# Reordering the lead-in of the first attention in a two-layer adaLN kernel

## The diff under test

The modulation columns move behind the transposes and take a bank of the other pool; their part of the modulation weights is loaded first, by itself, and the rest behind the first activations. More zero matmuls run ahead of the transposes and of the key projection, none ahead of the modulation columns. The first queries leave PSUM by VectorE; the key copies of the first tile go around them. `consts` is loaded for 15 rows only, on a tile that GpSimd has cleared, and the mask has a semaphore of its own. The modulation matmuls move into the second tile and make all 128 rows at once, so the gates are worked out on 128 partitions, in six steps spread over the third tile, without the trip of the rows through DRAM. The weight splits, output and expert scaling move within the list. In the expert layer GpSimd's gated residual waits for VectorE's `y_low`.

```diff
+CONSTS = TB * BANDS + 3
-        self.keep = {"MC": 13 * BANK, "HT": 38 * BANK, "M": 4 * BANK, "KB": 2 * BANK, "K": 2 * BANK, "Q": BANK,
+        self.keep = {"HT": (22 if causal else 38) * BANK, "M": 4 * BANK, "KB": (5 if causal else 2) * BANK, "K": 2 * BANK, "Q": BANK,
...
-                if k[0] == 0 and not att.causal:
+                if k[0] == 0:
                     sh["clock"].keep(pe, pv, att.keep["HT"])
...
-        if kind == "Q":
+        if kind == "Q" and k[0]:                              # ScalarE
...
+        if kind == "Q" and k[0] == 0:                         # VectorE
+            slot = self.slot(kind, *k)
+            slot.wait_ready(dve)
+            wait_all(dve, w["hot_ready"])
+            nc.vector.tensor_scalar(qs[:, 0, :], slot.bank, w["q_rows"][:, 0:1], None, ALU.add).then_inc(slot.read, 1)
...
-        pool.wait_ge(sem["h_ready"], 1)
+        pool.wait_ge(sem["y_low_ready"], 1)
         nc.gpsimd.tensor_tensor(self.gh[:, :, :], self.h[:, :, :], spread(mods[:, 2, :]), ALU.mult)\
...
-    early = [("HT", 0), ("HT", 1), ("KB", 0), ("KB", 1), ("QB", 0), ("QB", 1), ("K", 0)]
-    a_keys, c_keys = ([("KE", 0, i) for i in range(att.per)] for att in (L0, L1))
+    turned = [("HT", 0), ("HT", 1)]
+    halves = [(kind, half) for kind in ("KB", "QB") for half in range(len(HALVES))]
+    first = lambda att: [("K", 0), ("KE", 0, 0), ("Q", 0)] + [("KE", 0, i) for i in range(1, att.per)]
     between = {
-        (0, 1): [("Q", 1), ("HIGH", 0), ("LOW", 0)], (0, 2): [("K", 1), ("KE", 1, 0), ("KE", 1, 1)],
-        (0, 3): [("KE", 1, 2), ("KE", 1, 3), ("MOD", 1), ("HIGH", 1), ("LOW", 1)], (0, 5): [("MOD", 2), ("HIGH", 2), ("LOW", 2)],
-        (0, 7): [("MOD", 3), ("HIGH", 3), ("LOW", 3)], (0, 9): [("V", 0)], (0, 10): [("GATES", 0)], (2, 1): [("WO", 0)],
-        (2, 4): [("W3", 0, 0)], (2, 7): [("W3", 0, 1)], (2, 10): [("W3", 1, 0)],
-        (3, 1): [("W3", 1, 1)], (3, 4): [("W3", 2, 0)], (3, 7): [("W3", 2, 1)]}
-    a_tasks = L0.tasks([("MC", 0)] + early + [("Q", 0)] + a_keys + [("MOD", 0)], between)
+        (0, 2): [("Q", 1)], (0, 4): [("K", 1)], (0, 9): [("V", 0)],
+        (1, 3): [("MOD", 0)], (1, 4): [("MOD", 1)], (1, 9): [("MOD", 2)], (1, 10): [("MOD", 3)],
+        (3, 0): [("WO", 0)], (3, 11): [("W3", 2, 1)]}
+    for n in range(4):
+        between.setdefault((0, 5 + n), []).append(("KE", 1, n))
+    for e, n in enumerate((5, 9, 10, 11)):
+        between.setdefault((0, n), []).extend([("HIGH", e), ("LOW", e)])
+    for n in range(6):
+        between.setdefault((2, 2 * n), []).append(("GATES", n))
+    for n in range(5):
+        between.setdefault((3, 2 + 2 * n), []).append(("W3", n // 2, n % 2))
+    a_tasks = L0.tasks(turned + [("MC", 0)] + halves + first(L0), between)
...
-                            (a["hot"][:, :], i["a_hot"]), (sh["consts"][:, :, :], i["a_consts"]),
-                             (sh["mask"][:, S - P:S], i["mask"])):
+            sp.wait_ge(ready["consts_zeros"], 1)
+            for dst, src in ((places_raw, i["a_places"]), (sh["consts"][0:CONSTS, :, :], i["a_consts"]),
+                             (a["q_rows"][:, :], i["a_q_rows"]), (a["hot"][:, :], i["a_hot"])):
                 sp.dma_start(dst, src).then_inc(loaded["places"], 16)
+            sp.dma_start(sh["mask"][:, S - P:S], i["mask"]).then_inc(loaded["mask"], 16)
...
-                    pool.dma_start(modrows_dram.rearrange("(a n) -> a n", a=1), rows.rearrange("p n k d -> p (n k d)"))\
-                        .then_inc(modrows_stored, 16)
-                    pool.wait_ge(modrows_stored, 16)
-                    pool.dma_start(mods[:, :, :, :].rearrange("p n k d -> p (n k d)"), row(modrows_dram))\
-                        .then_inc(loaded["mods"], 16)
+                    n = k[0]
+                    scales, gates, signs = mods[:, :, 1, :], mods[:, :, 2, :], sign[:, :, :]
+                    if n == 0:
+                        for task in range(4):
+                            Slot(slots, "a", "MOD", task).wait_read(pool)
+                        nc.gpsimd.tensor_scalar(scales, scales, 1.0, None, ALU.add).then_inc(ready["mods"], 1)
+                    if n == 1:
+                        steps.then(nc.gpsimd.tensor_scalar(signs, gates, 0.0, 2.0, ALU.is_ge, ALU.mult))
...
+            act.dma_start(wmod[:, 0, 0:2 * D], i["wmod0"][:, 0:2 * D]).then_inc(loaded["wmod_first"], 16)
             for dst, src in ((cT[:, 0, :], i["c0T"]), (cT[:, 1, :], i["c1T"])):
                 act.dma_start(dst, src).then_inc(loaded["c"], 16)
-            for n in range(2):
-                act.dma_start(wmod[:, n, :], i[f"wmod{n}"]).then_inc(loaded[f"wmod{n}"], 16)
...
+            act.dma_start(wmod[:, 0, 2 * D:], i["wmod0"][:, 2 * D:]).then_inc(loaded["wmod0"], 16)
+            act.dma_start(wmod[:, 1, :], i["wmod1"]).then_inc(loaded["wmod1"], 16)
...
-                        last = nc.tensor.matmul(slot.bank[0:1, 0:3 * D], csilu[:, n, 0:1],
+                        last = nc.tensor.matmul(slot.bank[:, 0:3 * D], csilu[:, n, 0:1].broadcast_to([P, P]),
```

More of the change, by code:

```diff
@@ L1140, in adaln_two_layers @@
     L0, L1 = Attention("a", 16, True), Attention("c", 8, False)
-    early = [("HT", 0), ("HT", 1), ("KB", 0), ("KB", 1), ("QB", 0), ("QB", 1), ("K", 0)]
-    a_keys, c_keys = ([("KE", 0, i) for i in range(att.per)] for att in (L0, L1))
+    turned = [("HT", 0), ("HT", 1)]
+    halves = [(kind, half) for kind in ("KB", "QB") for half in range(len(HALVES))]
+    first = lambda att: [("K", 0), ("KE", 0, 0), ("Q", 0)] + [("KE", 0, i) for i in range(1, att.per)]
     between = {
-        (0, 1): [("Q", 1), ("HIGH", 0), ("LOW", 0)], (0, 2): [("K", 1), ("KE", 1, 0), ("KE", 1, 1)],
-        (0, 3): [("KE", 1, 2), ("KE", 1, 3), ("MOD", 1), ("HIGH", 1), ("LOW", 1)], (0, 5): [("MOD", 2), ("HIGH", 2), ("LOW", 2)],
-        (0, 7): [("MOD", 3), ("HIGH", 3), ("LOW", 3)], (0, 9): [("V", 0)], (0, 10): [("GATES", 0)], (2, 1): [("WO", 0)],
-        (2, 4): [("W3", 0, 0)], (2, 7): [("W3", 0, 1)], (2, 10): [("W3", 1, 0)],
-        (3, 1): [("W3", 1, 1)], (3, 4): [("W3", 2, 0)], (3, 7): [("W3", 2, 1)]}
-    a_tasks = L0.tasks([("MC", 0)] + early + [("Q", 0)] + a_keys + [("MOD", 0)], between)
+        (0, 2): [("Q", 1)], (0, 4): [("K", 1)], (0, 9): [("V", 0)],
[10 more added lines that the diff above has]
+    a_tasks = L0.tasks(turned + [("MC", 0)] + halves + first(L0), between)
     a_tasks += [("P1", 0), ("P1", 1), ("P2", 0), ("P2", 1)]
-    c_tasks = L1.tasks(early + [("Q", 0)] + c_keys,
+    c_tasks = L1.tasks(turned + halves + first(L1),
                        {(0, 1): [("K", 1), ("KE", 1, 0), ("KE", 1, 1), ("Q", 1)], (0, 4): [("V", 0)]})
@@ L1184, in adaln_two_layers @@
         slots = [Slots(banks[:, 0:S_BANKS, :], sem("scores_ready"), [sem(f"scores{n}_read") for n in range(S_BANKS)],
-                       ("KB", "S", "GU", "GV", "TR"), layers),
+                       ("MC", "KB", "S", "GU", "GV", "TR"), layers),
                  Slots(banks[:, 6:8, :], sem("misc_ready"), [sem(f"misc{n}_read") for n in range(2)],
-                       ("MC", "MOD", "HT", "QB", "Q", "K", "V", "M", "OT", "P1", "P2", "XT", "DN"), layers)]
+                       ("MOD", "HT", "QB", "Q", "K", "V", "M", "OT", "P1", "P2", "XT", "DN"), layers)]
         X = sb("X", [P, TB, D])
@@ L1203, in adaln_two_layers @@
         mods = sb("mods", [P, 4, 3, D])
-        modrows_dram = nc.dram_tensor("modrows_dram", (12 * D,), F32).ap()
         cT, csilu = sb("cT", [P, 2, 1]), sb("csilu", [P, 2, 1])
         loaded = {n: sem(f"{n}_loaded") for n in
-                  ("x", "c", "wmod0", "wmod1", "first", "places", "second", "small", "w12_first",
-                   "w12_second", "w3", "raw", "c_first", "c_second", "mods")}
+                  ("x", "c", "wmod_first", "mask", "wmod0", "wmod1", "first", "places", "second", "small", "w12_first",
+                   "w12_second", "w3", "raw", "c_first", "c_second")}
         ready = {n: sem(f"{n}_ready") for n in
-                 ("silu", "a_places", "c_places", "a_scaled", "c_scaled", "modrows", "wo", "x_biased", "fold",
-                  "a_zeros", "c_zeros", "mask_zeros", "c_heads", "raw_zeros", "high",
+                 ("silu", "a_places", "c_places", "a_scaled", "c_scaled", "mods", "wo", "x_biased", "fold",
+                  "a_zeros", "c_zeros", "mask_zeros", "consts_zeros", "c_heads", "raw_zeros", "high",
                   "low", "w3", "wd")}
-        ln_chain, mod_chain, modrows_stored = sem("ln_chain"), sem("mod_chain"), sem("modrows_stored")
+        ln_chain, mod_chain = sem("ln_chain"), sem("mod_chain")
         out_chain = sem("out_chain")
@@ L1225, in adaln_two_layers @@
         c["heads"] = sb("c_heads", [P, 8, 2, 2, L1.dk + 1])
-        sign = c["heads"][0:1, :, :, :, :].rearrange("p r a t c -> p (r a t c)")[:, 0:4 * D]\
+        sign = c["heads"][:, :, :, :, :].rearrange("p r a t c -> p (r a t c)")[:, 0:4 * D]\
             .rearrange("p (n d) -> p n d", n=4)
@@ L1262, in adaln_two_layers @@
```

(53 more changed lines are left out.)

## The program it belongs to

```python
mod = (silu(L0_c) @ L0_wmod).reshape(8, 6, 1, 128)            # sa, ca, ga, sb, cb, gb
ga, gb = ((2 * (g >= 0) - 1) * maximum(abs(g), 0.25) for g in (ga, gb))
h = layernorm(x) * (1 + ca) + sa
x = x + ga * causal_alibi_attention(h, W_qkv, b_qkv, W_out, b_out)     # 16 heads of 8
h = layernorm(x) * (1 + cb) + sb
x = x + gb * moe(h, ...)                                       # RMS norm, 8 experts of 352, top 2, adds its input
# second layer: the same frame, other weights
h = layernorm(x) * (1 + ca) + sa
x = x + ga * attention(layernorm(h) * gamma + beta, ...)       # 8 heads of 16
x = x + gb * fp4_mlp(layernorm(x) * (1 + cb) + sb, ...)        # blockwise FP4 quantized
```

## Baseline

| | before |
|---|---|
| median of 3 runs | 266.93 us |
| profiled execution, its own time | 266.4 us |
| span of its slowest core | 264.7 us |
| TensorE busy | 234.1 us (88%) |
| VectorE / ScalarE / GpSimd busy | 151.6 / 110.1 / 64.5 us |
| chain that ended last: TensorE / VectorE / ScalarE / GpSimd | 62% / 14% / 9% / 5% |

### Profiler output for the unedited kernel

One profiled execution on the slowest core, in us unless ns is written; L12 is line 12 of the kernel. 1 busy time (PEld: TensorE's weight loads), 2 busy tenths in 40 slices (PEclk: granted clock), 3 DMA queues, 4 the chain that ended last, 5 costly groups with the idle time before them and its releaser, 6 DMA issues.

```text
span 264.7 us, 3564 instructions; the slowest of 8 cores (255.2 to 264.7 us)
## 1 busy us (share of the span) xinstructions
PE 234.1 (88%) x1166; PEld 144.6 (55%) x1166; DVE 151.6 (57%) x472; ACT 110.1 (42%) x207; POOL 64.5 (24%) x76
## 2 busy tenths in 40 slices
PE   6668979699979797999896999997989999889895
PEld 2533256455553352688776888843455547437363
DVE  2323494275860166385888657672386773614984
ACT  3354727348566331253421333106308752671240
POOL 5100598264732225032291001030000000101000
PEclk9686595599997999799997999999595998897999
DMA  5894043400000008400000000000000000000001
GB/s 141 236 295 115 0 108 115 120 0 2 1 1 2 0 25 154 104 0 0 4 0 0 2 0 0 2 0 1 0 0 0 4 0 0 2 0 0 0 2 40
DMA packets 7217, 9.77 MB, mean 37 GB/s; under 512 B 2432, under 2 KB 5312, under 8 KB 7200
## 3 DMA queue, kind: packets, MB, share of 16 engines
q1 hardware_dynamic: 6448, 7.97, 11.6%
q10 hardware_dynamic: 576, 0.79, 1.2%
q0 software_dynamic: 176, 0.79, 1.0%
HBM read 9.28 MB, written 0.27 MB: 36 GB/s over the span
## 4 chain that ended last, share of the span: by engine, by line
PE 62%; DVE 14%; ACT 9%; POOL 5%; issue 5%; DMA 3%; ACTq 0%; DVEq 0%; POOLq 0%
PE banks L743 10%; PE banks L760 7%; PE banks L486 7%; PE banks L503 7%; PE banks L468 6%; PE banks L221 6%; PE banks L450 4%; PE banks L519 3%; DMA a_pt<-in_wmod 3%; ACT a_pt L581 2%; PE banks L443 2%; PE banks L472 1%; PE banks L1003 1%; ACT head_keys L568 1%; PE banks L1552 1%
## 5 line engine op out<-in xcount | busy, mean ns | idle before, releaser
L630 DVE CUSTOM_DVE_ANT_0 sums<-banks,mask 128x256 bf16<-128x256 f32 (+2 forms) x64 | 28.7, 488 | 26.3 <-PE banks L468 26.0
L221 PE MATMUL banks<-zeros_bf 128*128 128x512 bf16 x153 | 41.2, 415 | 1.4 <-POOL zeros_bf L1357 1.4
L468 PE MATMUL banks<-head_keys,qs 128*128 128x512 f32 (+2 forms) x96 | 40.2, 461 | 1.9 <-ACT head_keys L570 1.0
L486 PE MATMUL banks<-qs,head_keys 128*128 128x512 f32 (+2 forms) x96 | 35.6, 432 | 2.0 <-ACT a_pt L581 1.2
L633 DVE TENSOR_REDUCE c_negmax<-banks 128x1 f32<-128x512 f32 x32 | 21.2, 687 | 13.3 <-PE banks L468 13.1
L581 ACT ACTIVATE a_pt<-banks 128x384 f32<-128x384 f32 (+1 forms) x48 | 23.8, 531 | 11.9 <-PE banks L486 11.4
L468 PEld LDWEIGHTS banks<-head_keys,qs 128*128 128x128 f32 x96 | 20.3, 228 | 15.2 <-issue 13.9
L486 PEld LDWEIGHTS banks<-qs,head_keys 128*128 128x128 f32 x96 | 18.5, 217 | 17.7 <-ACT a_pt L581 7.2
L760 PE MATMUL banks<-w,moe_hid 128*128 128x128 f32 (+1 forms) x192 | 24.5, 288 | 2.9 <-DVE X L882 2.9
L760 PEld LDWEIGHTS banks<-w,moe_hid 128*128 128x128 f32 (+1 forms) x192 | 24.1, 203 | 4.4 <-issue 3.7
L221 PEld LDWEIGHTS banks<-zeros_bf 128*128 128x128 bf16 x153 | 15.0, 104 | 20.4 <-issue 6.3
(11 more groups left out here) (214 smaller groups left out, 344.7 us busy)
## 6 DMA issues: line engine op xcount, KB each, us to landing
w_raw<-in_W1T SPq DMA_DIRECT2D x2, 704.0 KB, 6.6
w_raw<-in_W2T SPq DMA_DIRECT2D x2, 704.0 KB, 9.1
w<-in_W3T SPq DMA_DIRECT2D x2, 512.0 KB, 10.7
a_pt<-in_wmod ACTq DMA_DIRECT2D x2, 384.0 KB, 7.4
mods<-modrows_dram POOLq DMA_DIRECT2D x1, 768.0 KB, 5.8
wv_wide<-in_Wv SPq DMA_DIRECT2D x1, 512.0 KB, 6.2
bv_wide<-in_bv SPq DMA_DIRECT2D x1, 512.0 KB, 8.1
w<-in_W3T SPq DMA_DIRECT2D x1, 384.0 KB, 12.3
```

Of the source, the lines that this page charges most:

```text
L221: self.nc.tensor.matmul(bank[:, 0:n], self.zeros[:, 0:P], self.zeros[:, 0:n], start=True, stop=True)
L468: last = nc.tensor.matmul(bank[:, c:c + att.keys(q)], qs[:, s, q * P:(q + 1) * P], self.head_keys(h)[:, 0:att.keys(q)], start=True, stop=True)
L486: last = nc.tensor.matmul(bank[:, c:c + S - first], self.head_keys(h)[:, kb * P:(kb + 1) * P], qs[:, s, first:S], start=True, stop=True)
L630: last = nc.vector.tensor_tensor_reduce(sums, bank[:, c:c + keys], sh["mask"][:, S - keys:S], 1.0, LOWEST, ALU.add, ALU.max, top)
```

## A guess before measuring

Up to about 57 us no one engine's work was taken to bound the kernel, with TensorE waiting and mostly at low clock, then busy; 1.5 + 3 + 0.5 + 2.2 + 0.9 = 8.1 us, forecast 258.5 us, range 252.5 to 264.

## Measured

Faster: a run takes 5.1% less time than it did.

The changed kernel takes 253.1 us (median of 4 runs, 252.6 to 253.99), the kernel before beside it 267.1 us (265.81 to 267.52, 4 runs): ratio 0.9493, 95% interval 0.9458 to 0.9528, so 14.0 us faster.

A forecast was written before the change was run, and what follows sets the result against it.

The forecast's parts named there:

- projections at full clock: Ahead of the first attention: more zero matmuls bridge a gap, so eight projection matmuls take about 1.8 us, not 3.6; 1.5 us.
- the first score: First attention: it no longer follows the first modulation matmul, and VectorE's query copy lets key copies start earlier; 3 us.
- modulations out of the first tile: First attention: four modulations leave the first tile's stretch and its head but return in the second tile; net about 0.5 us.
- gates that no longer hold up the first value matmuls: First attention: the first value matmuls' wait for GpSimd's masks, behind the gates, goes; 2.2 us.
- the residual in the expert stage: Expert stage: moving GpSimd's residual product from beside two VectorE multiplies, which took 1.48 us on the chain, gives 0.9 us.
- The four terms that act ahead of the output projection of the first attention: Lead-in and first attention: projections 1.5, first score 3, modulations 0.5 and the value matmuls' wait 2.2 us.
- microseconds saved in the lead-in should reach the end almost whole: After about 57 us TensorE is busy nearly throughout, so time saved before then should show almost fully in the end.
- The way to the other side: Third and fourth tiles: gates and expert scaling delay masks, value matmuls wait, the clock falls; 269 us, slower given 0.08.

## Looking back

### Why the prediction was right in direction, and which step of it failed

The forecast was 258.5 us, a gain of 8.4, with 252.5 to 264 as the range; 253.1 us was measured, 14.0 less than before. Its terms were 1.5 us for projections at full clock, 3 for the first score, 0.5 for modulations out of the first tile, 2.2 for gates that no longer hold up the first value matmuls, and 0.9 for the residual in the expert stage. The direction followed from the mechanisms that these terms name. That the time fell inside the range, near its lower end, was partly luck: two thirds of the gain came through the clock behind the first attention, which no term holds.

The step that failed is the 0.9 us for the residual. It was priced by the length of a pause alone, as if TensorE's clock behind the first attention would not change; that one wait took 4.7 to 8.4 us off the kernel. The second attention's first queries, which no term held, gave up to 4.4 us. The four terms that act ahead of the output projection of the first attention sum to 7.2 us, and 4.7 were left there. The sentence that microseconds saved in the lead-in should reach the end almost whole held in the kernel's time: with the new lead-in alone the output projection begins 4.3 us earlier (median of the cores), and the kernel takes 4.5 us less. The median core ends only 2.1 us earlier in that run; in it all eight cores instead of five meet a low clock in the second attention.

**The main cause.** Two thirds of the gain come from two small parts that act behind the first attention, through TensorE's clock: in the expert stage GpSimd's product for the gated residual starts later, and in the second attention VectorE instead of ScalarE copies out the first queries. With these two undone and the new lead-in kept the kernel took 262.2 us, with the whole change 253.1: 9.1 us. With these two alone in the kernel before it took 258.3 us instead of 266.5: 8.2 us. The new lead-in by itself accounts for 4.5 us (262.2 against 266.7 beside it).

- The part that matters most is one wait of GpSimd. Before, its 128x512 product of the gated residual began with the last two multiplies of the expert norm on VectorE; these took 1.47 us, and 0.48 us without it. TensorE's pause behind them was 1.46 us against 0.47 (the two lines below, before and after). As a term that is 1.0 us, close to the 0.9 that the forecast had.

```profile
104.13 0.44 PE L729 MATMUL banks<-ident,hn 128*128 128x128 f32 x2 [1.46 <-DVE hn L830]
...
99.23 0.44 PE L736 MATMUL banks<-ident,hn 128*128 128x128 f32 x2 [0.47 <-DVE hn L837]
```

- Behind the longer pause the granted clock fell to 0.50 (1.2 of 2.4 GHz) in the first expert on 18 of 24 profiled cores, in the three kernels in which the product starts at once; on none of 40 in the five in which it waits. Then 16 matmuls took 5.54 us instead of 4.00 (slowest cores, before and after).
- All these 18 cores had another low stretch at the fourth expert, where 24 matmuls took 4.5 us instead of 2.92. With the product late and the new lead-in none of 24 cores had it.
- The second attention's lead-in had been 3.8 us slower (from the first spreading of its keys to the maxima of its first tile 15.1 us on the slowest core, instead of 11.3), of which 0.65 us are a longer pause and the rest clock. Its low stretch showed only where the product was early and ScalarE copied out the first queries as well (13 of 16 cores; 0 of 48 in the other six kernels). With the new lead-in and the late product, moving the queries back cost 0.7 us alone; with the early product, 4.4 (262.2 - 257.8).

The Trainium skill, "TensorE: Matmul & The Clock Gate", section "What's actually happening", says that the clock gate is set by how busy the array was of late, and that the watch runs freely and does not restart with a kernel. The traces agree as far as they go: in the kernel before the same pause of TensorE ahead of the fourth expert's 24 matmuls was 2.23 us on core 0, with 2.92 us for them, and 2.20 us on core 5, with 4.54.

```profile
139.02 2.92 PE L760 MATMUL banks<-w,moe_hid 128*128 128x128 f32 x24 [2.23 <-DVE X L882]
...
141.06 4.54 PE L760 MATMUL banks<-w,moe_hid 128*128 128x128 f32 x24 [2.20 <-DVE X L882]
```

So the length of a pause alone does not settle it. What separates the cores is where the pause lies: on each of the 64 profiled cores (eight kernels) the granted clock changes only at evenly spaced instants, which differ from core to core. Ahead of the fourth expert the pause is 2.1 to 2.2 us on all of them. On the 27 cores that were low there the clock fell between 0.2 us before and 0.9 us after the 24 matmuls began; on the other 37 no such instant lay there, and the last one was 0.4 to 1.6 us earlier.

This also links the two low stretches. A low clock in the first expert makes its matmuls 1.5 us longer, and on 17 of the 18 cores the fourth expert's then begin 1.4 to 1.6 us later against these instants (2.3 us on one, whose first low stretch was longer), where the clock falls again; on the 46 cores without it both begin at the same place within 0.15 us. With the product late and the old lead-in, nine of 16 cores come to the experts 2.5 us or more behind an instant and are low at the fourth expert without being low at the first; with the late product and the new lead-in all 24 come at 0.5 to 1.1 us, and none is low. This fits with what the late product alone gave with the old lead-in, 5.3 us and not the 8.4 it gave with the new one: on four cores the fourth expert was still slow. So the lead-in has a share in what the later parts give, through the place to which it moves the stage. All this is read from the traces; no run moved a pause without changing anything else.

**The lead-in, term by term.** The projections took 2.0 us instead of 3.6, as forecast; but with as few zero matmuls as before, and the projections at 3.6 us again, the kernel took 252.7 us, so nothing of this term is seen at the end. The first score came 5.2 us earlier (forecast 1.5 + 3). The modulations came back almost whole, 4.7 of 4.8 us, in the second tile. The wait of the first value matmuls for GpSimd, 2.2 us, is gone. Of the 7.2 us up to the output projection 4.7 were left: what was overlooked is a new collision of GpSimd with VectorE. The two tiny instructions that make up the maxima of a tile, 128x16 each, took 0.18 and 0.19 us in three of the four tiles before, the first of them 0.68 in the third (shortest, median and longest in ns):

```profile
L643 DVE CAST maxparts<-a_negmax x4: 182/183/679, 36.3 to 77.3; 128x16 fp32r<-128x16 f32 x4
L645 DVE TENSOR_TENSOR maxparts<-a_negmax,maxparts x4: 186/189/192, 36.5 to 77.5; 128x16 fp32r<-128x16 f32 x4
```

In the changed kernel the expert weights' low parts run on GpSimd just when the first tile's come. VectorE, and under it GpSimd:

```profile
27.33 1.27 DVE L650 CAST maxparts<-a_negmax 128x16 fp32r<-128x16 f32 x1 [0.23 <-DVE a_negmax L637]
28.63 1.60 DVE L652 TENSOR_TENSOR maxparts<-a_negmax,maxparts 128x16 fp32r<-128x16 f32 x1
...
25.24 4.94 POOL L1368 TENSOR_TENSOR w_low<-w_raw,w_high 128x704 fp32r<-128x704 f32 x3 [0.72 <-ACT w_high L1514]
```

That is 2.5 us more in the first tile (2.2 to 2.9 on the eight cores), and 1.8 in the fourth (0.95 and 1.19 us, beside the scaling of expert weights; much the same on all cores), and TensorE's wait for these maxima grew from 2.0 to 6.4 us in all. The reading is from the traces; no run moved the low parts elsewhere. The Trainium skill, "SBUF — State Buffer", section "SBUF: two separate sides", describes such a lock: VectorE, in some of its forms, and GpSimd take one pair of ports as an exclusive lock for a whole instruction. The trace agrees: the first instruction got through at 28.6 us, the second at 30.2, when GpSimd was between two of its instructions of 1.7 us or done.

**The way to the other side** was that gates and expert scaling hold up the masks of the third and fourth tile. It did not come about: the value matmuls waited for a mask for 1.0 us in all from 50 to 90 us, as long as before.

### What to carry to other kernels

Price a pause of the matrix engine by the clock of the stage behind it, not by its length alone: here 1.0 us off one pause took 4.7 to 8.4 us off the kernel. The same pause cost 1.6 us on one core and nothing on another, by where it fell, so a change anywhere ahead of it can move such a cost in or out: measure a gain of this kind again after the next change. Look for pauses whose length is made by two other engines meeting, since a wait on the idle one of the two costs nothing; and when work is moved about in an engine's order, check what it meets at the new place, above all the short instructions that everything waits for. A change made of many moves should be split by stage early: the parts in the lead-in brought a third of this gain.

### What the runs showed of the hardware

- TensorE's granted clock fell to half behind pauses of 1.0 to 2.2 us between busy stretches, on some cores and not on others with the same instructions and the same pause (2.23 us: full clock; 2.20 us: half). On 64 cores the place of the pause against the core's evenly spaced clock instants separates the two: at the fourth expert the fall came from 0.2 us before to 0.9 us after the matmuls' start on 27 cores, and 37 cores that had no instant there kept full clock.
- One low stretch can bring the next by delaying what follows: behind one at the first expert (1.5 us longer) came one at the fourth on 18 of 18 cores; without the first, with the new lead-in and the late product, on 0 of 24.
- A VectorE instruction of 128x16 that takes 0.18 us took up to 1.67 us while GpSimd worked through 128x704 subtractions of 1.7 us each (core 5 of the changed kernel).
- The six GpSimd instructions of the gates take as long on 128 partitions as on one (1.95 us against 1.93 for the longest), so spreading them over all partitions cost nothing but the place in the order.
